# Sparse graph attention: the dense tile's second product spread over the ring of sparse tiles

### What does this kernel compute?

```python
h = jnp.maximum(_layernorm(x), 0.0)             # x: (8192, 256)
feat_1, feat_2 = h @ a[:F], h @ a[F:]
e = jax.nn.leaky_relu(feat_1 + feat_2.T, 0.2)
att = jnp.where(adj > 0, e, NEG_INF)            # adj: (8192, 8192), 0 or 1, diagonal 1
U = jax.nn.softmax(att, axis=1)
prop_u = U @ h                                  # first product
rowsum = jnp.sum(U * 0.5 * U, axis=1)
xi = h * rowsum[:, None]
feat = coe[2] * (prop_u - xi) + (1 - coe[2]) * (h + prop_u - xi)
feat = jnp.sign(feat) * jnp.where(jnp.abs(feat) > 1e-6, jnp.abs(feat) - 1e-6, 0.0)
pu = U @ feat                                   # second product
odd = feat - coe[3] * pu
even = pu + odd * rowsum[:, None]
odd = coe[0] * odd + (1 - coe[0]) * h0
return x + coe[1] * even + (1 - coe[1]) * odd
```

### What was edited?

Tile 0 is now always flagged. Its second product is no longer taken ahead of the ring: each turn of the ring loads one 128x128 block of tile 0's transposed weights (`PTR`, 64 KB) beside the tile's own rows of `feat_d`, which were loaded there already, and TensorE multiplies the two into a PSUM accumulator of its own (`ACC3`) before it turns to the gathered slots. The output of tile 0 is made from that accumulator after the last turn, and stored straight to its place. The old path stays for further flagged tiles (`each_other`); there are none here.

A flagged tile now has no slot of its own in the first pass, so that tile 0 gathers the tail slot alone, where it gathered all 17. VectorE's chain in the first pass is trimmed: a duplicate of the key codes, one addition, one small product and one copy go, and one comparison for the flag comes in. In the second pass the gathers have no index limit any more; VectorE clamps the indices when it copies them into the ring.

```diff
...
@@ -521,7 +521,7 @@
...
-        def gather_slots(pool, t, g, ids, table, w, arrived):
+        def gather_slots(pool, t, g, ids, table, w, arrived, **limit):
...
                 with pool.If(slots > k + 1):
                     pool.indirect_dma_start(out=g[:, k, 0:w], out_offset=None, in_=table,
                                             in_offset=bass.IndirectOffsetOnAxis(ap=ids[:, k:k + 1], axis=0),
-                                            bounds_check=N - 1, oob_is_err=False).then_inc(arrived, 16)
+                                            **limit).then_inc(arrived, 16)
...
@@ -648,10 +648,10 @@
...
+                    gather_slots(pool, t, G[:, u], IDS[:, u], haug_d, AUG, gathered[u], bounds_check=N - 1, oob_is_err=False)
...
-                    gather_tail(pool, G[:, u], IDT[:, u:u + 1], haug_d, AUG, gathered[u])
+                    gather_tail(pool, G[:, u], IDT[:, u:u + 1], haug_d, AUG, gathered[u], bounds_check=N - 1, oob_is_err=False)
...
@@ -763,45 +763,40 @@
...
-                        ts(BITS[:, 0:kk], KS[:, 0:kk], 2.0 ** (NB - 1), None, ALU.add)
-                        A_.mark(ts(CODE[:, 0:kk], KS[:, 0:kk], 2.0 ** (NB - 1), None, ALU.add))
+                        A_.mark(ts(CODES[:, 0:kk], KS[:, 0:kk], 2.0 ** (NB - 1), None, ALU.add))
                     if on_c:
                         C_.need()
-                        C_.mark(tt(q_z, s[:, 3:4], invz, ALU.mult))
-                    if on:
-                        A_.need()
-                        A_.mark(tt(LOW[:, 0:kk], CODE[:, 0:kk], NCODE[:, 0:kk], ALU.bitwise_and))
+                        C_.mark(stt(q_z, s[:, 3:4], invz, invz, ALU.mult, ALU.mult))
+                    if on:
+                        A_.need()
+                        A_.mark(tt(CODES[:, kk:2 * kk], CODES[:, 0:kk], NCODE[:, 0:kk], ALU.bitwise_and))
                     if on_c:
                         C_.need()
-                        C_.mark(stt(row, q_z, 0.5, invz, ALU.mult, ALU.mult))
...
-                        C_.mark(tt(coef, one_m[:, 2:3], row, ALU.subtract))
-                    if on:
-                        A_.need()
-                        A_.mark(ts(E9[:, 0:2 * kk], BITS[:, 0:2 * kk].bitcast(i32), 23, 9,
-                                   ALU.logical_shift_right, ALU.logical_shift_left))
+                        C_.mark(stt(coef, q_z, -0.5, one_m[:, 2:3], ALU.mult, ALU.add))
+                    if on:
+                        A_.need()
+                        A_.mark(nc.vector.tensor_copy(BITS[:, 0:2 * kk], CODES[:, 0:2 * kk]))
                     if on_c:
                         C_.need()
...
+                        A_.need()
                         tt(TWO[:, 0:kk], E9[:, kk:2 * kk], E9[:, 0:kk], ALU.is_lt)
-                        tt(JK[:, 0, 0:kk], E9[:, 0:kk], CI[:, 0:kk], ALU.add)
-                        A_.mark(tt(JK[:, 0, kk:2 * kk], E9[:, kk:2 * kk], CI[:, 0:kk], ALU.add))
+                        A_.mark(tt(JK[:, 0, 0:2 * kk].rearrange("p (e k) -> p e k", e=2), E9[:, 0:2 * kk].rearrange("p (e k) -> p e k", e=2),
+                                   CI[:, 0:kk].rearrange("p (e k) -> p e k", e=1).broadcast_to([P, 2, kk]), ALU.add))
                     if on_b:
                         dve.wait_ge(w_spread, tb + 1)
-                        stt(JNKW[:], IOTAK, kb, SPW, ALU.is_equal, ALU.mult, accum_out=m[:, 8:9]).then_inc(we_made, 1)
+                        stt(JNKW[:], IOTAK, kb, SPW, ALU.is_equal, ALU.mult, accum_out=WE[:, cb]).then_inc(we_made, 1)
...
                         dve.wait_ge(we_made, tb + 1)
-                        ts(RW[:, ub], IOTA1[:], ROWE[:, cb], m[:, 8:9], ALU.is_equal, ALU.mult).then_inc(rw_ready, 1)
-                        nc.vector.tensor_copy(WE[:, cb], m[:, 8:9])
+                        ts(RW[:, ub], IOTA1[:], ROWE[:, cb], WE[:, cb], ALU.is_equal, ALU.mult).then_inc(rw_ready, 1)
...
-                        ts(empty, deg, float(-N), DENSE, ALU.is_equal, ALU.mult)
+                        if isinstance(t, int) and t == 0:
+                            ts(empty, deg, 0.0, DENSE, ALU.mult, ALU.add)
+                        else:
+                            ts(empty, deg, float(-N), DENSE, ALU.is_equal, ALU.mult)
...
                         dve.wait_ge(sums_made, t + 1)
-                        A_(stt(JNKD[:], SUMS[:, 0:KS1], float(P), ONES_K[:, 0:KS1], ALU.is_gt, ALU.mult, accum_out=D))
-                        A_.mark(ts(CTL[0:1, col, 0], D[0:1], 0.0, None, ALU.add))
+                        A_(stt(JNKD[:], SUMS[:, 0:KC], float(P), ONES_K[:, 0:KC], ALU.is_gt, ALU.mult, accum_out=over))
+                        A_(stt(D, over, float(KC), over, ALU.is_lt, ALU.mult))
+                        A_.mark(ts(CTL[0:1, col, 0], D[0:1], 1.0, None, ALU.max))
                         A_.mark(stt(JNKP[:], IOTAE[:, 0:KC], D, SUMS[:, KC:2 * KC], ALU.is_equal, ALU.mult, accum_out=pre))
-                        ts(FLG[0:1, col], SUMS[0:1, KS1:KC], float(P), None, ALU.is_gt)
+                        ts(FLG[0:1, col], over[0:1], float(KC), None, ALU.is_equal)
                         A_.mark(ts(left, n_all, D, 0.0, ALU.subtract, ALU.max))
                         A_.need()
...
-                        A_.mark(stt(kcc[:, u:u + 1], D[0:1], 16.0, kcc[:, u:u + 1], ALU.mult, ALU.add))
+                        A_.mark(stt(kcc[:, u:u + 1], D[0:1], 1.0, kcc[:, u:u + 1], ALU.max, ALU.add))
                         ts(MASKD[:, u], IOTA1[:, 0:KR], D, None, ALU.is_lt)
                         A_.need()
-                        ts(CTL[0:1, col, 1], kcc[:, u:u + 1], 0.0, None, ALU.add)
+                        ts(CTL[0:1, col, 1], kcc[:, u:u + 1], 16.0, None, ALU.mult)
...
                 nc.vector.reciprocal(INVZ[:], ZQ[:, :, 0])
-                step(ts(lkey[:, 0], FLG[:], -1.0, 1.0, ALU.mult, ALU.add))
-                step(tt(lkey[:, 0], CTL[:, :, 0], lkey[:, 0], ALU.mult))
-                step(ts(CTL[:, :, 0], lkey[:, 0], 1.0, None, ALU.max))
...
                 nc.vector.tensor_copy(COUNT[:], ksm[:, 3:4])
+                ts(OTHERS[:], ksm[:, 3:4], 1.0, 0.0, ALU.subtract, ALU.max)
...
+        def each_other(eng, body):
+
+            count = eng.value_load(OTHERS[0:1, 0:1], min_val=0, max_val=NT - 1)
+            with eng.If(count > 0):
+                with eng.Fori(0, count) as n:
+                    body(n)
+            with eng.Else():
+                eng.nop()
...
         ACC2 = MOV[:, 0:F]
+        OWN = 2 * KF + 4 * RING * F + RING * P + 2 * F
+        PTR = W2F[:, OWN:OWN + RING * P].rearrange("p (v e) -> p v e", v=RING)
+        TD, OD0 = (W2F[:, OWN + RING * P + i * F:OWN + RING * P + (i + 1) * F] for i in range(2))
+        ACC3 = MISC[:, 0:F]
...
@@ -1181,12 +1194,16 @@
                         sp.dma_start(XR[:, v], x[bass.ds(t * P, P), :]).then_inc(t2_loaded[v], 16)
                         sp.dma_start(H0R[:, v], h0[bass.ds(t * P, P), :]).then_inc(t2_loaded[v], 16)
                         sp.dma_start(FR[:, v], feat_d[bass.ds(t * P, P), :]).then_inc(t2_loaded[v], 16)
+                        sp.dma_start(PTR[:, v], pt_d[0, :, bass.ds(t * P, P)]).then_inc(t2_loaded[v], 16)
                     if live(3):
                         ts_, rs, vs = ring_earlier(t, r, v, 3)
-                        sp.wait_ge(out_made, ts_ + 1 + RING)
-                        sp.dma_start(out[bass.ds(ts_ * P, P), :], OR[:, vs]).then_inc(out_kept[vs], 16)
+                        if isinstance(ts_, int) and ts_ == 0:
+                            sp.sem_inc(out_kept[vs], 16)
+                        else:
+                            sp.wait_ge(out_made, ts_ + 1 + RING)
+                            sp.dma_start(out[bass.ds(ts_ * P, P), :], OR[:, vs]).then_inc(out_kept[vs], 16)
...
                 def place(n):
-                    d = tile_of(sp, n)
+                    d = tile_of(sp, n + 1)
...
-                each_dense(sp, dense)
+                each_other(sp, dense)
                 ring_turns(sp, body, 1, 3)
+                sp.wait_ge(own_made, 1)
+                sp.dma_start(out[0:P, :], OD0).then_inc(own_kept, 16)
+                sp.wait_ge(own_kept, 16)
...
-                each_dense(sp, place)
+                each_other(sp, place)
...
             def _(pe):
                 def body(t, r, v, live):
                     slots = slots_of(pe, t)
+                    pe.wait_ge(t2_loaded[v], 64 * r + 64)
+                    nc.tensor.matmul(ACC3, PTR[:, v], FR[:, v], start=False, stop=False)
                     pe.wait_ge(diag2_begun, t + 1)
                     pe.wait_ge(out_made, t - 1 + RING)
                     pe.wait_ge(gathered2[v], pe.value_load(ARR[0:1, bass.ds(t, 1)], min_val=16, max_val=16 * KS1 * NT))
@@ -1253,13 +1275,16 @@
...
+                each_other(pe, dense)
+                nc.tensor.matmul(ACC3, zeros[:], a_row[:, 0:F], start=True, stop=False)
                 ring_turns(pe, body, 0, 0)
+                nc.tensor.matmul(ACC3, zeros[:], a_row[:, 0:F], start=False, stop=True).then_inc(own_done, 1)
```

(90 more changed lines are left out.)

### Where does the old version spend its time?

The page is one execution under the profiler, slowest core; times in us unless marked ns, Lnnn a source line. Parts: engine busy times, 40 slices in busy tenths (PEclk is TensorE's granted clock), DMA queues, the critical chain, the costliest instruction groups (busy, mean ns, idle before and its releaser), DMA issues. The chain is left out here.

```text
span 1655.9 us, 27922 instructions
## 1 busy us (share of the span) xinstructions
PE 945.4 (57%) x3388; PEld 568.4 (34%) x3450; DVE 1033.6 (62%) x5875; ACT 845.8 (51%) x1523; POOL 623.6 (38%) x661
## 2 busy tenths in 40 slices
PE   0023677666666666666665666652366755655564
PEld 0001344433333333333333333332354644443332
DVE  6765666787787778877787777876630212233443
ACT  2455566777777777776677666731521212111111
POOL 1003654443332222222122211220017477777775
PEclk9998787888887787777777777765686977777777
DMA  4888677888898888888888888732469644565775
GB/s 121 321 326 311 229 278 282 339 338 335 333 346 327 335 336 320 338 319 328 333 311 331 309 328 323 262 135 89 155 212 307 206 129 142 153 181 168 205 210 147
DMA packets 142671, 434.58 MB, mean 262 GB/s; under 512 B 28458, under 2 KB 103815, under 8 KB 126112
## 3 DMA queue, kind: packets, MB, share of 16 engines
q1 hardware_dynamic: 110464, 358.20, 58.7%
q0 software_dynamic: 32176, 76.08, 14.9%
HBM read 421.12 MB, written 30.05 MB: 272 GB/s over the span
## 5 line engine op out<-in xcount | busy, mean ns | idle before, releaser
L271 ACT ACTIVATE SG<-W,ABOVE 128x4096 bf16<-128x4096 f32 x128 | 474.4, 3706 | 78.4 <-DVE cnt L715 77.2
L530 POOL DMA_INDIRECT R<-haug_d,IDS x244 | 243.9, 1000 | 674.0 <-issue 673.7
L283 PE MATMUL TP<-SG,FOLD 128*128 128x512 bf16 x993 | 319.3, 465 | 83.8 <-ACT SG L271 73.2
L572 ACT ACTIVATE DG<-ident,WSR 128x128 f32<-128x128 f32 x228 | 75.0, 391 | 350.2 <-PE ACC L586 323.5
L581 PE MATMUL ACC<-R,DG 128*128 128x256 f32 x546 | 215.6, 552 | 0.0
L283 PEld LDWEIGHTS TP<-SG,FOLD 128*128 128x128 bf16 x1024 | 120.5, 127 | 200.0 <-ACT SG L271 75.5
L580 PE MATMUL ACC<-XHO,ZB 128*128 128x256 bf16 x128 | 42.8, 334 | 229.0 <-ACTq L574 90.2
L1285 DVE SCALAR_TENSOR_TENSOR W<-ACC,SELF,W 128x256 f32<-128x256 f32 x64 | 31.0, 484 | 216.6 <-PE ACC L586 216.2
L581 PEld LDWEIGHTS ACC<-R,DG 128*128 128x128 f32 x546 | 138.8, 271 | 25.2
L530 POOL DMA_INDIRECT R<-feat_d,IDR x115 | 116.5, 1013 | 53.5 <-issue 51.4
L530 POOL DMA_INDIRECT W<-feat_d,IDR x113 | 114.6, 1014 | 34.4 <-issue 32.9
(11 more groups left out here) (269 smaller groups left out, 2261.2 us busy)
## 6 DMA issues: line engine op xcount, KB each, us to landing
W<-in_adj_dram SPq DMA_DIRECT2D x128, 2048.0 KB
haug_d<-R POOLq DMA_DIRECT2D x8, 1056.0 KB, 8.4
HTS<-haug_d SPq DMA_DIRECT2D x64, 132.0 KB
R<-haug_d SPq DMA_DIRECT2D x8, 1056.0 KB, 7.1
R<-in_x_dram SPq DMA_DIRECT2D x8, 1024.0 KB, 6.7
feat_d<-FTS SPq DMA_DIRECT2D x64, 128.0 KB
SG<-feat_d SPq DMA_DIRECT2D x8, 1024.0 KB, 8.4
W<-in_x_dram SPq DMA_DIRECT2D x64, 128.0 KB
```

What stands on the lines that cost most here:

```text
L271: nc.scalar.activation(SG[:, u, half(h)], W2[:, u, half(h)], ACT.Sign, scale=2.0 ** 100, bias=ABOVE[:], accum_out=DEG[:, u, h:h + 1]).then ...
L283: nc.tensor.matmul(KP[u], FOLD[:, b], SG[:, u, b * FW:(b + 1) * FW], start=False, stop=False)
L530: pool.indirect_dma_start(out=g[:, k, 0:w], out_offset=None, in_=table, in_offset=bass.IndirectOffsetOnAxis(ap=ids[:, k:k + 1], axis=0), b ...
L572: nc.scalar.mul(DG[:, u, k], ident[:], weights[:, k:k + 1])
```

### How fast was the old version?

| what | before |
|---|---|
| median of 3 runs | 1657.73 us (1654.65 to 1659.29) |
| profiled execution | 1657.5 us, span 1655.9 us |
| VectorE (DVE) busy | 1033.6 us, 62% |
| TensorE (PE) busy | 945.4 us, 57% |
| ScalarE (ACT) busy | 845.8 us, 51% |
| GpSimd (POOL) busy | 623.6 us, 38% |
| sign passes (128 on ACT) | 474.4 us busy, idle before them 78.4 us, of which 77.2 us until the degree sum on DVE |

### Did it help?

Change in run time: -3.1%.

The changed kernel takes 1607.72 us (median of 4 runs, 1605.4 to 1609.07), the kernel before 1658.51 us beside it. The ratio is 0.9693 with a 95% interval of 0.9668 to 0.9718: faster by about 51 us. The profiled execution took 1606.5 us.

What follows compares the result with a forecast made beforehand. GpSimd's gathers were taken to set the pace in the second product's ring, VectorE in the first pass. The terms summed as 1657.7 - 18.7 + 6 - 2 - 20 - 11 = 1612 us, range 1580 to 1645 us.

Steps and rivals of the forecast that it cites:

- this gap: Second product's ring: GpSimd's 18.75 us idle until the ring turns lies on the path, not the whole product; minus 18.7 us.
- The additional product in the ring: One more fp32 product per ring tile, placed ahead of the wait for gathers, mostly hides; plus 6 us for light tiles.
- The prediction's strongest rival: Additional product unhidden, 0.9 us on 64 ring tiles (58 us), first pass gives nothing; about 1695 us; chance of slower 0.05.
- The index limit: Gathers of the second pass: the limit's cost can't be read from the rows; nothing was put.
- VectorE's trims: First pass: four short instructions a tile go, one comes; 31 us over 64 tiles, some hidden, so minus 20 us.
- Tile 0's slots: First pass: tile 0 gathers one slot in place of 17; minus 11 us taken of 21 us.
- The end: End of the kernel: copying the dense tile to its place falls away; minus 2 us, an estimate.

### Why the prediction held, and what in it did not

**Main cause.** The second pass is set by GpSimd's issue of 292 gathers. Before the change TensorE took the dense tile's second product ahead of the ring, and GpSimd, which had filled the ring's four tiles, sat idle for 18.75 us. In the changed kernel the gathers run through without a gap: 291 steps of 1.25 us make 364 of the 368 us from the first to the last. With the old order alone put back the kernel took 1635.2 us instead of 1607.7 us: 27 us, the largest part of the gain of 51 us. The prediction put minus 18.7 us for this gap: it said that moving the product is worth the gap alone and not the whole product, which lasted 52 us (1249.4 to 1301.0 us; TensorE was busy for 38 of them and waited for loads in the rest). That was right, and slightly low: with the gathers that the change also made faster the gap was 23.3 us when the old order came back.

**The additional product in the ring** was put at plus 6 us. It costs nothing that can be measured: with the product left out the kernel took 1605.4 us, a ratio to the kernel before that lies within the changed kernel's interval, and the last gather began at the same 1596 us. TensorE waited for the gathers of its tile anyway, and the product stands ahead of that wait: between 1320 and 1590 us these waits sum to 91 us with the product and 118 us without it. The prediction's strongest rival, a product that does not hide and costs 58 us, did not come about.

**The index limit**, which the change takes off the second pass's gathers, was left at nothing, since no row told its price. That was the mis-sized term of the second pass: with the limit put back the kernel took 1621.2 us, 13 us more, and the mean gather took 1005 ns instead of 953 ns, with the indices clamped in both. A change of 0.05 us is worth its full 292-fold here, because each gather stands in the chain that ends the kernel. The Trainium skill, "DMA: Bandwidth & Descriptors", section "SWDGE vs HWDGE vs iDMA", says that for a transfer issued from GpSimd a core of GpSimd computes the descriptors in software. The row of the gathers, which shows GpSimd busy for 0.95 us with each, fits this, but no run shows at which step the limit is paid.

**VectorE's trims** were put at minus 20 us, from four instructions less and one more (a comparison for the flag) at 0.16 us each. That VectorE's chain sets the period of the first pass was right: leaving out one short step moved the time by 13 us, with the transfers' busy share at 0.88 to 0.89. The size was wrong: beyond its first ten tiles the first pass gained 4.6 us. The instructions had been priced by their durations, with one guess at how much hides. The four that went were worth 0.28 us a tile together: with them back the kernel took 1623.9 us, 16 us more. The one that came in stands in the chain with a wait on either side and costs 0.19 us by the starts around it, 0.24 us by the distance from tile to tile: without it the kernel took 1594.4 us, 13 us less. So the new step took back most of what the trims gave. The Trainium skill, "VectorE: DVE Perf Modes", section "The DRAIN you can't avoid", reports eight copies that took the same time with a semaphore after each as with one after the last only, and says that "the semaphore costs nothing extra here". No run here repeats that comparison. For the short instructions of this chain it can't be taken as a price: two that do not depend on one another started 0.08 us apart (852.03 and 852.11 us in the changed kernel, each 0.17 us long), and the step that waited for a result took 0.19 us. How much of the 0.19 us is the semaphore and how much the wait for the result itself was not separated.

**Tile 0's slots** in the first pass were put at minus 11 us of 21 us of gathers. With the 17 slots back the kernel took 1616.8 us, 9 us more; tile 1's gathers began 11.0 us later and not 21 us, since in the changed kernel GpSimd still waits 9.4 us before it begins them. That term held.

**The end** gained 3.4 us (12.2 us from the last gather to the end before, 8.8 us after), where 2 us were estimated, as the dense tile's rows are no longer copied to their place.

The forecast of 1612 us lay 4 us above the time. That it came so close is luck, as errors of its terms cancelled: the trims brought about 15 us less than was put, while the limit taken off brought 13 us that were not counted, and the 6 us for the additional product were not spent. Undone one at a time the parts add up to 53 us (27 + 13 + 9 + 16 - 13, by medians), against 51 us measured; by the ratios to the kernel before, each timed beside it, they add up to about 63 us (30 + 16 + 10 + 18 - 11), so that the sum is no close check. They are not strictly additive either, since a faster gather is worth less while a gap stands open. The 2 us lost in the dense tile's first product between the passes may be chance: from the last degree sum to the first gather of the second pass it is 133.1 us before and 131.1 to 135.0 us in the changed kernel and its six variants.

### To carry to other kernels

In this kernel, work that held one engine ahead of a loop cost the loop's bottleneck only from the moment when its buffers were full. In such a case move the work into the loop, ahead of a wait that its engine has anyway, and look for the gap in the bottleneck's own timeline, not at the length of the work. Price a short VectorE instruction by the distance from one start to the next: here an independent one cost 0.08 us, and one that waited for the result before it 0.19 us or more, so that one new dependent step ate most of four trims. Where one engine issues hundreds of like operations in the chain, a few per cent off each can be worth more than a large piece of hidden work: here 0.05 us off each of 292 gathers was worth 13 us, while leaving out the hidden product was worth nothing that could be measured.

### What was not expected of the hardware?

The index limit on an indirect transfer costs GpSimd about 0.05 us of each gather (1005 against 953 ns on average, from one start to the next 1.30 against 1.25 us), with every index clamped into the range. And VectorE's busy time (318.7 and 318.2 us in 400 us of the first pass, before and after) did not show that each tile has about three instructions less. One reason can be seen in the trace: short instructions overlap (0.17 us long, 0.08 us apart), so that one less need not shorten the busy time; that this is the whole reason is not shown.
